# Two weight tiles of a pair held side by side, chunk by chunk, in a block-quantized feed-forward kernel

## The edit

The two tiles of a unit are interleaved: the staging buffer holds 16 chunks of 256 columns, 128 of the first tile and 128 of the second. One transfer of 2 MB fills it, with one semaphore; Abs, sticky and division become one instruction each over 4096 columns. In ScalarE's order the whole Abs pass stands ahead of `inter_abs`, and the whole sticky pass at the end of the iteration; in VectorE's order `tree1` comes behind the whole division rather than between its halves. The host lays the weights out accordingly.

```diff
-                    if v >= 2:
-                        h.wait_ge(w_y, 2 * (v - 2) + i + 1)
+                    if v >= 2:
+                        h.wait_ge(w_y, v - 1)
...
-                    h.dma_start(out=wtile(v, i), in_=src).then_inc(d_w[v % 2][i], 16)
+                    h.dma_start(out=WST[v % 2][:], in_=(wguA if kind == "gu" else wdA)[g, t]).then_inc(d_w[v % 2], 16)
...
-                                h.matmul(psG(n, hf)[:], wq[:, c * 128:(c + 1) * 128], xs,
+                                h.matmul(psG(n, hf)[:], wq[:, c * 256:c * 256 + 128], xs,
...
-                    h.activation(ABS[:, i * 2048:(i + 1) * 2048], hi_of(wtile(v, i)), Act.Abs).then_inc(w_abs, 1)
+                    h.activation(ABS[:], hi_of(WST[v % 2][:]), Act.Abs).then_inc(w_abs, 1)
...
-                    h.activation(lobf(wtile(v, i)), lo16(wtile(v, i)), Act.Copy, scale=STICKY).then_inc(w_stk, 1)
+                    h.activation(lobf(WST[v % 2][:]), lo16(WST[v % 2][:]), Act.Copy, scale=STICKY).then_inc(w_stk, 1)
...
                     if v + 1 < NU:
-                        weight_abs(v + 1, 0)
+                        weight_abs(v + 1)
                     if gu_index(w) is not None:
                         inter_abs(gu_index(w))
-                    if v + 1 < NU:
-                        weight_abs(v + 1, 1)
...
-                    if v + 1 < NU:
-                        weight_sticky(v + 1, 0)
                     if dn_index(u) is not None:
                         e = dn_index(u) + 1
                         (down_copy if e < LAST else y_square)(e)
                     if v + 1 < NU:
-                        weight_sticky(v + 1, 1)
+                        weight_sticky(v + 1)
...
-                    a = pair3(ABS[:])
-                    h.wait_ge(w_abs, 2 * v + 2)
-                    h.tensor_tensor(a[:, :, 0:8], a[:, :, 0:8], a[:, :, 8:16], Alu.max).then_inc(w_l1, 1)
+                    a = chunks(ABS[:])
+                    h.wait_ge(w_abs, v + 1)
+                    h.tensor_tensor(a[:, 0:8], a[:, 0:8], a[:, 8:16], Alu.max).then_inc(w_l1, 1)
...
-                    inv = WINV[:, i * 128:(i + 1) * 128].unsqueeze(1).broadcast_to([128, NC, 128])
+                    inv = WINV[:].unsqueeze(1).broadcast_to([128, NC, 256])
...
-                    em = WEM[:].rearrange("p (i m) -> p i m", m=128).unsqueeze(2).broadcast_to([128, 2, NC, 128])
-                    h.tensor_tensor(pair3(WQ[v % 2][:]), pair3(Y16[:]), em, Alu.mult).then_inc(w_q, 1)
+                    em = WEM[:].unsqueeze(1).broadcast_to([128, NC, 256])
+                    h.tensor_tensor(chunks(WQ[v % 2][:]), chunks(Y16[:]), em, Alu.mult).then_inc(w_q, 1)
...
                         if v < NU:
-                            weight_div(v, 0)
+                            weight_div(v)
                         for k in slots[:1]:
                             inter_mul(k)
                         for k in slots[1:]:
                             inter_div(k)
                         if v + 1 < NU:
                             tree1(v + 1)
                         for k in slots[1:]:
                             inter_clip(k)
-                        if v < NU:
-                            weight_div(v, 1)
                         if v + 1 < NU:
                             tree2(v + 1)
```

More of the change, by code:

```diff
@@ L116, in build_program @@
     onesh = nc.dram_tensor("onesh", [128, 128], F32, kind="ExternalInput").ap()
-    wgA = nc.dram_tensor("wgA", [NG, NC, 128, H], F32, kind="ExternalInput").ap()
-    wuA = nc.dram_tensor("wuA", [NG, NC, 128, H], F32, kind="ExternalInput").ap()
-    wdA = nc.dram_tensor("wdA", [NG, NC, 128, H], F32, kind="ExternalInput").ap()
+    wguA = nc.dram_tensor("wguA", [NG, NC, 128, 2 * H], F32, kind="ExternalInput").ap()
+    wdA = nc.dram_tensor("wdA", [NG, NC // 2, 128, 2 * H], F32, kind="ExternalInput").ap()
     yout = nc.dram_tensor("y", [NC, 128, T], F32, kind="ExternalOutput").ap()
@@ L159, in build_program @@
         lobf = lambda ap: ap.bitcast(BF16).rearrange("p (n two) -> p n two", two=2)[:, :, 0]
-        wtile = lambda v, i: WST[v % 2][:, i * 2048:(i + 1) * 2048]
-        pair3 = lambda ap: ap.rearrange("p (i c m) -> p i c m", i=2, m=128)
+        chunks = lambda ap: ap.rearrange("p (c m) -> p c m", m=256)
         part = [YB[:, 0:HT], YB[:, HT:2 * HT], IABS[:].bitcast(F32), IRUN[:].bitcast(F32)]
@@ L203, in build_program @@
         d_xo = [sem(f"d_xo{c}") for c in range(NC)]
-        d_w = [[sem(f"d_w{s}{i}") for i in range(2)] for s in range(2)]
+        d_w = [sem(f"d_w{s}") for s in range(2)]
         d_acc = [sem(f"d_acc{i}") for i in range(4)]
@@ L261, in _, with load @@
             def _(h):
-                def load(v, i):
+                def load(v):
                     kind, g, t = UNITS[v]
[L264 to L267, removed]
                     if v >= 2:
-                        h.wait_ge(w_y, 2 * (v - 2) + i + 1)
+                        h.wait_ge(w_y, v - 1)
                     else:
                         h.wait_ge(wat_cast, 4)
-                    h.dma_start(out=wtile(v, i), in_=src).then_inc(d_w[v % 2][i], 16)
+                    h.dma_start(out=WST[v % 2][:], in_=(wguA if kind == "gu" else wdA)[g, t]).then_inc(d_w[v % 2], 16)
                 h.dma_start(out=WST[0][:, 0:2048], in_=wkA).then_inc(d_wat[0], 16)
@@ L293, in _ @@
                     h.dma_start(out=islot(c), in_=xown[c]).then_inc(d_xo[c], 16)
[L294 to L298, removed]
+                for v in range(3):
+                    load(v)
                 for c in range(NC):
@@ L302, in _ @@
                 for v in range(3, NU):
-                    for i in range(2):
-                        load(v, i)
+                    load(v)
                     if v >= 4 and UNITS[v - 4][0] == "dn" and UNITS[v - 4][1] == NG - 2:
@@ L441, in _ @@
                                 xs = XQ[:, c * T + hf * HT:c * T + (hf + 1) * HT]
-                                h.matmul(psG(n, hf)[:], wq[:, c * 128:(c + 1) * 128], xs,
+                                h.matmul(psG(n, hf)[:], wq[:, c * 256:c * 256 + 128], xs,
                                          start=(c == 0), stop=(c == NC - 1))
-                                mm = h.matmul(psU(n, hf)[:], wq[:, 2048 + c * 128:2048 + (c + 1) * 128], xs,
+                                mm = h.matmul(psU(n, hf)[:], wq[:, c * 256 + 128:(c + 1) * 256], xs,
                                               start=(c == 0), stop=(c == NC - 1))
@@ L463, in _ @@
                                 for c in range(NC):
-                                    mm = h.matmul(psD(e)[:], wq[:, i * 2048 + c * 128:i * 2048 + (c + 1) * 128],
+                                    mm = h.matmul(psD(e)[:], wq[:, c * 256 + i * 128:c * 256 + (i + 1) * 128],
                                                   src[:, c * T + hf * HT:c * T + (hf + 1) * HT],
@@ L486, in _, with weight_abs @@
             def _(h):
-                def weight_abs(v, i):
-                    h.wait_ge(d_w[v % 2][i], 16 * (v // 2 + 1))
+                def weight_abs(v):
+                    h.wait_ge(d_w[v % 2], 16 * (v // 2 + 1))
                     if v >= 1:
@@ L492, in weight_abs, with weight_sticky @@
                         h.wait_ge(x_run, NC - 1)
-                    h.activation(ABS[:, i * 2048:(i + 1) * 2048], hi_of(wtile(v, i)), Act.Abs).then_inc(w_abs, 1)
-                def weight_sticky(v, i):
-                    h.activation(lobf(wtile(v, i)), lo16(wtile(v, i)), Act.Copy, scale=STICKY).then_inc(w_stk, 1)
+                    h.activation(ABS[:], hi_of(WST[v % 2][:]), Act.Abs).then_inc(w_abs, 1)
+                def weight_sticky(v):
+                    h.activation(lobf(WST[v % 2][:]), lo16(WST[v % 2][:]), Act.Copy, scale=STICKY).then_inc(w_stk, 1)
                 def silu(n, hf):
@@ L573, in _ @@
                     h.activation(obf[:, hf * HT:(hf + 1) * HT], bank[3 + hf][:], Act.Copy).then_inc(o_cp, 1)
[L574 to L577, removed]
+                weight_abs(0)
+                weight_sticky(0)
                 for n in range(2 * NC):
@@ L583, in _ @@
                     if n == 2 * NC - 4:
[L584 to L587, removed]
+                        weight_abs(1)
+                        weight_sticky(1)
                 for hf in range(2):
@@ L635, in tree1 @@
                 def tree1(v):
-                    a = pair3(ABS[:])
-                    h.wait_ge(w_abs, 2 * v + 2)
-                    h.tensor_tensor(a[:, :, 0:8], a[:, :, 0:8], a[:, :, 8:16], Alu.max).then_inc(w_l1, 1)
+                    a = chunks(ABS[:])
+                    h.wait_ge(w_abs, v + 1)
+                    h.tensor_tensor(a[:, 0:8], a[:, 0:8], a[:, 8:16], Alu.max).then_inc(w_l1, 1)
                 def tree2(v):
-                    a = pair3(ABS[:])
+                    a = chunks(ABS[:])
                     h.wait_ge(w_l1, v + 1)
-                    h.tensor_tensor(a[:, :, 0:4], a[:, :, 0:4], a[:, :, 4:8], Alu.max).then_inc(w_l2, 1)
```

(34 more changed lines are left out.)

## The computation

```python
def _quantize_mx(x, ebits, mfrac, emax_elem, max_norm):   # blocks of 32 along the last axis
    amax = max |x| of the block
    scale = 2 ** (floor(log2(amax)) - emax_elem)
    return _quantize_elem(x / scale, ebits, mfrac, max_norm) * scale

gate  = q_act(x) @ q_w(w_gate).T          # x: 8192 x 2048, w_gate, w_up: 8192 x 2048
up    = q_act(x) @ q_w(w_up).T
inter = silu(gate) * up
y     = q_act(inter) @ q_w(w_down).T      # w_down: 2048 x 8192
x     = layernorm(x + y)
```

## The kernel as it stood

| what | value |
|---|---|
| time, median of 3 runs | 1957.96 us (1955.7 to 1967.89) |
| time of the profiled execution | 1954.54 us |
| its span on the slowest core | 1953.0 us |
| VectorE (DVE) busy | 1665.0 us, 85% |
| TensorE (PE) busy | 1549.2 us, 79% |
| ScalarE (ACT) busy | 1103.3 us, 56% |
| VectorE waits in `tree1` for the Abs pass | 58.7 us in 30 waits, the longest 9.2 us |
| ScalarE waits in the Abs pass for a load of down weights | 18.9 us in 12 waits, the longest 3.4 us |

### Profiler output for the unedited kernel

How to read it: one execution, slowest core, us unless ns; L and a number is a source line. 1 busy time by engine, 2 the same in 40 slices (tenths; PEclk the granted TensorE clock), 3 DMA queues, 4 the chain that set the end, 5 groups by cost and what they waited for, 6 DMA issues and landing times.

```text
span 1953.0 us, 22224 instructions; the slowest of 8 cores (1947.2 to 1953.0 us)
## 1 busy us (share of the span) xinstructions
PE 1549.2 (79%) x6824; PEld 693.0 (35%) x6824; DVE 1665.0 (85%) x1944; ACT 1103.3 (56%) x820; POOL 197.0 (10%) x164
## 2 busy tenths in 40 slices
PE   3879006999988999899989987999888878886760
PEld 2534002444433433344433333444333333332220
DVE  1363888999999999888999998789999989987758
ACT  3524224677666666667666666676666656644420
POOL 0000000000000000022000000220000002226670
PEclk8879558999999999999999999999999989997885
DMA  8701212443333333489533334995333339972104
GB/s 257 268 1 44 94 78 87 141 161 130 132 127 129 130 130 129 141 191 214 166 131 130 131 127 130 206 209 168 129 130 130 130 108 245 246 218 89 45 1 172
DMA packets 57573, 274.53 MB, mean 141 GB/s; under 512 B 6896, under 2 KB 7792, under 8 KB 32368
## 3 DMA queue, kind: packets, MB, share of 16 engines
q1 hardware_dynamic: 43632, 247.94, 37.9%
q0 software_dynamic: 13824, 25.17, 8.6%
HBM read 231.15 MB, written 41.94 MB: 140 GB/s over the span
## 4 chain that ended last, share of the span: by engine, by line
PE 35%; DVE 26%; issue 21%; ACT 9%; DMA 6%; SPq 1%; DVEq 1%; ACTq 0%; POOLq 0%; POOL 0%
PE bank L442 12%; PE bank L444 12%; PE bank L464 7%; ACT ABS L493 6%; DVE WQ L700 5%; DMA WST<-wdA 3%; DVE Y L692 3%; DVE ABS L644 2%; DVE Q L725 1%; DVE ABS L639 1%; DMA IQ<-xprev 1%; DVE INTER L750 1%; DVE Y L681 1%; PE bank L419 1%; PE bank L421 1%
## 5 line engine op out<-in xcount | busy, mean ns | idle before, releaser
L442 PE MATMUL bank<-XQ,WQ 128*128 128x512 bf16 x2048 | 788.2, 385 | 139.4 <-DVE WQ L700 91.5
L444 PE MATMUL bank<-XQ,WQ 128*128 128x512 bf16 x2048 | 788.2, 385 | 0.0
L496 ACT ACTIVATE WST<-WST 128x2048 bf16<-128x2048 uint16 x192 | 469.3, 2493 | 0.0
L681 DVE SCALAR_TENSOR_TENSOR Y<-WST,WINV 128x2048 f16<-128x2048 f32 x192 | 443.7, 2313 | 2.6 <-ACT WST L496 0.6
L493 ACT ACTIVATE ABS<-WST 128x2048 bf16<-128x2048 bf16 x192 | 363.2, 1901 | 25.0 <-DMA WST<-wdA 18.9
L464 PE MATMUL bank<-IQ,WQ 128*128 128x512 bf16 x1536 | 345.2, 386 | 40.2 <-DVE WQ L700 38.2
L442 PEld LDWEIGHTS bank<-XQ,WQ 128*128 128x128 bf16 x2048 | 202.6, 99 | 403.7 <-issue 175.2
L444 PEld LDWEIGHTS bank<-XQ,WQ 128*128 128x128 bf16 x2048 | 202.5, 99 | 242.0 <-issue 13.6
L504 ACT ACTIVATE INTER<-bank 128x512 f32<-128x512 f32 x128 | 76.4, 597 | 310.6 <-PE bank L444 300.3
L700 DVE TENSOR_TENSOR WQ<-Y,WEM 128x4096 bf16<-128x4096 f16 x96 | 220.8, 2300 | 22.8 <-DVE Y L692 21.1
L464 PEld LDWEIGHTS bank<-IQ,WQ 128*128 128x128 bf16 x1536 | 151.2, 99 | 230.2 <-issue 59.6
(11 more groups left out here) (116 smaller groups left out, 1103.6 us busy)
## 6 DMA issues: line engine op xcount, KB each, us to landing
WST<-wgA SPq DMA_DIRECT2D x64, 1024.0 KB, 5.8
WST<-wuA SPq DMA_DIRECT2D x64, 1024.0 KB, 4.9
WST<-wdA SPq DMA_DIRECT2D x64, 1024.0 KB, 6.8
resd<-YB POOLq DMA_DIRECT2D x54, 256.0 KB, 7.9
IQ<-xprev SPq DMA_DIRECT2D x16, 512.0 KB, 8.0
INTER<-xown SPq DMA_DIRECT2D x16, 512.0 KB, 16.0
resd<-INTER SPq DMA_DIRECT2D x16, 512.0 KB, 2.6
INTER<-resd SPq DMA_DIRECT2D x16, 512.0 KB, 12.0
```

The costliest lines, as they stand in the source:

```text
L442: h.matmul(psG(n, hf)[:], wq[:, c * 128:(c + 1) * 128], xs, start=(c == 0), stop=(c == NC - 1))
L444: mm = h.matmul(psU(n, hf)[:], wq[:, 2048 + c * 128:2048 + (c + 1) * 128], xs, start=(c == 0), stop=(c == NC - 1))
L496: h.activation(lobf(wtile(v, i)), lo16(wtile(v, i)), Act.Copy, scale=STICKY).then_inc(w_stk, 1)
L681: h.scalar_tensor_tensor(Y16[:, i * 2048:(i + 1) * 2048].rearrange("p (c m) -> p c m", m=128), wtile(v, i).rearrange("p (c m) -> p c m", m ...
```

## A guess before measuring

The prediction took VectorE to set the pace in gu units and TensorE in dn units. Its terms summed as 1958 - 7 - 4 + 2 = 1949 us, with 1922 to 1982 us as the range.

## Timing with the edit

The edit hardly moved the run time (-0.49%).

With the change the kernel takes 1952.14 us (median of 18 runs) against 1963.62 us before in the same sessions. The ratio is 0.9951, with a 95% interval of 0.9937 to 0.9964, so it became faster by 0.49%, about 9.6 us.

A forecast was written before the change was run, and what follows sets the result against it.

The forecast's parts named there:

- The fixed part of one division, 0.1 us in 72 units, 7 us: VectorE, 64 gu units and 8 dn units of group 2: one division's fixed part goes, about 7 us saved.
- Some of the wait for Abs, 4 us: First tree level on VectorE: of 58.7 us waiting for Abs, 4 us go; most lies where TensorE sets the pace.
- the busy share of 97%: dn units: TensorE sets the pace, busy 97.30 of 100 us, with VectorE at 87.63.
- The later refill, 2 us lost in the dn units: Load of 2 MB: 8 to 10 us, hidden in gu units; in dn units perhaps 12 us, 2 us lost.
- The sticky pass delays the division, as the way to a slower kernel: dn units: load 2 us late in 24 units, moved sticky pass delays division; near 1995 us; over 1% slower: 0.2.

## Review

### Why the prediction was right, and where its terms were not

The main cause of the outcome is the order on VectorE, not the merging. With the first tree level put behind the division and nothing merged, the kernel took 0.9953 of the time before, and with the whole change 0.9951. The forecast of 1949 us, 9 us less, was right in its total. Two of its three terms were wrong: one promised 7 us, most of it in gu groups that in fact lost 5.3 us, and the other promised 4 us where some 10 us were won. That these errors cancelled is luck.

**The fixed part of one division, 0.1 us in 72 units, 7 us.** It is 0.07 us: 4.34 us from start to start instead of twice 2.20. (The 2.26 us of the earlier trace rows, from which the prediction worked, end at a first tree level that had just waited for Abs; where the next instruction waits for nothing, it is 2.20.) The Trainium skill, Perfetto Trace Analysis, section Optimizing Scalar/DVE Operations, gives about 60 ns of overhead per VectorE instruction on SBUF; the 0.07 us agrees. But in gu groups 1 to 3, where VectorE is the limit, nothing of it was seen: they became 5.3 us slower. Moving the first tree level from between the halves to behind the division put it next to the second level, which needs its result and so starts 0.19 us later. With 0.07 us saved, 0.12 us in each of 48 units is 5.8 us. Putting an independent pass between the two levels in those groups, on top of the change, took 7.5 us off them and brought the kernel to 0.9909 of the time before. The prediction read the price of an instruction from one start to the next, but not that this price depends on whether the next one needs the result. In the third dn group, whose units also quantize activations and have other passes between the two levels, the unit did become 0.07 us shorter (16.77 to 16.70 us).

**Some of the wait for Abs, 4 us.** This term was sized too small, and it is the gain: 5.4 us in the first gu group and 4.9 us in the first two dn groups. VectorE's wait in the first tree level fell from 58.7 to 23.4 us, each on the slowest core. The prediction counted little of it, because most was to lie where TensorE sets the pace. It does not lie there: on that core before the change 26.3 us were in the last dn group, 14.9 us in the first two dn groups and 13.9 us in the first gu group. In the last dn group the waits shrank to 3.3 us, and the group still became 1.3 us longer.

In the first two dn groups TensorE did nearly set the pace, as the prediction says. The products of one unit take it 13.97 us, and ahead of each unit it stood idle a few tenths of a microsecond, until VectorE's last step had been done. The kernel before:

```profile
877.86 13.97 PE L464 MATMUL bank<-IQ,WQ 128*128 128x512 bf16 x64 [0.47 <-DVE WQ L700]
892.33 13.97 PE L464 MATMUL bank<-IQ,WQ 128*128 128x512 bf16 x64 [0.39 <-DVE WQ L700]
906.99 13.97 PE L464 MATMUL bank<-IQ,WQ 128*128 128x512 bf16 x64 [0.58 <-DVE WQ L700]
```

Over the last five units of both groups that is 4.1 us before the change and 0.7 us after it, and nothing with VectorE's order alone (sums of medians over the cores whose products are all recorded), which is most of the 4.9 us. So the busy share of 97% was right, and the idle 3% were what could be won. TensorE waited because the next unit's Abs, late with its load, held up the second half of this unit's division: in those units of the first dn group VectorE waited 0.94 to 1.84 us for Abs, after the change 0 to 0.95 us (medians over the cores). With only ScalarE's order changed, the dn groups took 257.4 us, no less than before, while the first gu group took 348.0 us: there Abs came too late only because the activations' Abs of 1.05 us stood in its middle, and either order cures it (350.7 us with VectorE's order alone).

**The later refill, 2 us lost in the dn units.** The sizes were about right: 2 MB land after 7.9 or 10.6 us. ScalarE's idle time ahead of its Abs passes rose from 25.0 to 85.2 us, of which waits for loads are 83.1 us (44.6 for down weights and 38.5 for the others: sum, times, longest):

```profile
ACT ABS L483 <- DMA WST<-wdA: 44.6, 19, 6.4
...
ACT ABS L483 <- DMA WST<-wguA: 38.5, 36, 3.9
```

Most of that costs little, because the first tree level now needs Abs later: the first two dn groups took 250.6 us, against 249.8 us with the order alone and two transfers of 1 MB. But in the second unit of the last dn group, where a load landed only after 14.3 us, it shows. ScalarE and then VectorE had to wait for it:

```profile
1714.45 3.62 ACT L483 ACTIVATE ABS<-WST 128x4096 bf16<-128x4096 bf16 x1 [6.09 <-DMA WST<-wdA]
...
1718.17 1.22 DVE L621 TENSOR_TENSOR ABS<-ABS 128x2048 bf16<-128x2048 bf16 x1 [2.92 <-ACT ABS L483]
```

That unit took 15.4 us, against 12.9 us with the order alone, and 13.8 to 15.2 us in the four other kernels with transfers of 2 MB (medians over the cores).

**The sticky pass delays the division, as the way to a slower kernel.** That came true, but in the last dn group only. The group took 164.2 us, against 158.2 us with the order alone. In its middle units the division waited 1.38 us for the merged sticky pass, yet a unit took 22.6 us, nearly the 22.5 us with the order alone: with that order the first tree level waited 1.43 us for Abs instead, so the wait had only changed its place. Most of the 6.0 us lies elsewhere: 2.5 us in the second unit, with the late load, 1.6 us in the third, where the division waited 2.82 us for the sticky pass, and 1.3 us in the last, which has no tree of a next unit that could wait in its stead (waits on core 7, times as medians over the cores). Splitting the sticky pass alone left 162.8 us; splitting the division too, so that its first half could start on the first half of the sticky pass, gave 159.5 us, and the third and the last unit took as long as with the order alone. The Trainium skill, Perfetto Trace Analysis, section Optimizing Scalar/DVE Operations, says that breaking up instructions may let work complete sooner where ScalarE or VectorE is not saturated but holds other engines up; VectorE was busy for some 149 of 165 us there, and the gain from the split agrees.

So merging by itself comes to nothing here. Against the order alone it saves 2.4 us in the first gu group and 2.9 us in the other three, and gives back 6.0 us in the last dn group. The 2.9 us are near the 0.07 us of the merged division times 48 units. Of the 2.4 us, 1.5 us lie in the group's third unit alone, which took 17.05 to 18.25 us in the five traces with the merged layout and 18.60 us with the order alone, so they are not shown to come from the merging.

### What to carry to other kernels

When a change merges instructions, list what moves in each engine's fixed order, and price the new neighbours too: a pass next to one whose result it needs costs more than the instruction that was saved. Where an engine is busy for 97% of a stretch, the gain is bounded by its idle time: look up what ends that, unit by unit, rather than counting the waits of another engine. A wait that disappears is not time won: in the last dn group 23 us of waits in the first tree level went, and the group became longer. A merged producer and a merged consumer lose the overlap of their halves where the consumer had been waiting for the first half.

### What the runs showed of the hardware

On VectorE the first tree level, a pass of 1.22 us, is followed after 1.14 us by a pass that does not need its result, and after 1.32 us by one that waits for it: the wait is worth 0.19 us (medians over all units and cores: 1.135 and 1.322 us). So the next pass starts 0.08 us ahead of the recorded end, or 0.10 us behind it. The Trainium skill, VectorE: DVE Perf Modes, section The DRAIN you can't avoid, states that a chain of VectorE instructions took as long with a semaphore after each as with one after the last alone. The rows here add that a wait for the instruction just ahead does cost time; no run here has those instructions without semaphores.

In the last dn group several of VectorE's passes take longer while GpSimd adds: the rounding pass (L667) 2.28 us, elsewhere 1.22 us. GpSimd's own additions stretch there too, in the changed kernel from 1.27 to 4.97 us:

```profile
1753.49 1.27 POOL L982 TENSOR_TENSOR IQ<-IQ 128x512 f32<-128x512 f32 x1
1755.57 4.97 POOL L980 TENSOR_TENSOR IQ<-IQ,INTER 128x512 f32<-128x512 f32 x1 [0.81 <-ACT IQ L533]
...
1764.40 1.44 POOL L982 TENSOR_TENSOR IQ<-IQ 128x512 f32<-128x512 f32 x1
1764.64 2.28 DVE L667 TENSOR_SCALAR Y<-Y 128x4096 uint16<-128x4096 uint16 x1
```

The second of these additions starts during the division (1755.00 to 1759.43 us) and ends at 1760.54 us. The Trainium skill, SBUF — State Buffer, section SBUF: two separate sides, tells of a port pair that VectorE and GpSimd lock against each other for a whole instruction; the lengths on both engines agree with that, and no run here isolates it.
